# A gated linear recurrence on one core: the key-value product of the next value column moved ahead of the scan of this one

## The chip, the cores and the metric

The kernel runs on one core of one Trainium2 chip. The metric is device time of one execution in microseconds (us), the median of several runs. A core has TensorE (PE, matrix products into PSUM), VectorE (DVE), ScalarE (ACT), GpSimd (POOL), SyncE (SP, which issues DMAs) and 16 DMA engines. Each engine works through a list of its own, in order, and the lists meet at semaphores: an instruction that waits holds up everything behind it on its engine.

## The reference, cut to what matters

The whole is a layer norm, a gated linear attention block with its own gated MLP and residual, another layer norm and a mixture of experts (top 2 of 8). x has 4 batches of 512 tokens with 256 columns. The change touches the recurrence of the attention block: 16 heads, key width 8, value width 16.

```python
q = xn @ Wq;  k = xn @ Wk * scaling;  v = xn @ Wv;  g = xn @ Wg + bg
gk = log_sigmoid(xn @ Wkg1 @ Wkg2 + bkg2) / 16.0
def step(S, inp):                       # over the tokens of a batch
    qt, kt, vt, gt = inp
    S = S * exp(gt)[..., None] + kt[..., None] * vt[..., None, :]
    ot = einsum('bhk,bhkd->bhd', qt, S)
    return S, ot
o = groupnorm_per_head(o);  x = x + (silu(g) * o) @ Wo
x = x + silu(xn2 @ W1) * (xn2 @ W3) @ W2     # xn2 = rmsnorm(x)
...
logits = xf @ gate_w + gate_b;  top 2 experts of each token, softmax over the two
out = sum over the chosen experts of alpha_e * score * (gelu(xf @ w1 + b1) @ w2 + b2)
```

## The kernel before, in words

**Layout.** In the recurrence the 128 partitions are 16 heads by 8 key columns, and the free dimension is the 512 tokens of one batch. The state for one value column d (0 to 15, `HD` = 16) is then one tile of 128 x 512, and the recurrence over tokens is one scan instruction. A batch has 16 such steps, called step d here; 4 batches make 64.

**One step d of the recurrence**, over four engines:

- spread(d), TensorE, `spread_v`, L709 and L710: two matmuls copy value column d of every head to the 8 partitions of that head, into the PSUM tile `ring[d % 2]`. It waits (L703) until the product of step d-2 has read that tile.
- product(d), VectorE, first half of `scan`, L1274: `kv[d % 2] = ring * k_sb`. It waits for the spread (L1269) and for the scan of step d-2, which read the same `kv` buffer (L1273).
- scan(d), VectorE, second half of `scan`, L1277: `state[d % 2]`, from `decay` and `kv`. It waits for product(d) (L1275) and for the query of step d-2 (L1276).
- query(d), POOL, L533: `qs[d % 8] = state * q_sb`, after scan(d).
- For every fourth step, d = 3, 7, 11, 15, the key sum (`sum_keys`, L724, four matmuls on TensorE) adds up the keys of four queries. For other d the function returns at once.

**The order of the work** is written out by hand, engine by engine. Four batches follow one another, shifted against each other:

1. Batch 0 alone: TensorE runs spread(d) and then `sum_keys(0, d - 2)` for each d (L881 to L888); VectorE runs its 16 steps, with weight splits after steps 6 and 9, the layer norm of batch 1 after steps 11 and 12 (`attn_stats`, `attn_norm`) and `attn_split(1)` after step 14. TensorE turns batch 1 (`zn_turn`) ahead of spread(15) and starts its projections (`attn_first`) behind it.
2. `between(routed, projected, attended)`, once after each batch: the batch just scanned is projected out, normed and enters its MLP (projected); the batch before it is routed to experts (routed: `residual`, `route_norm`, `route_x3`, `choose`, `place`); the next batch gets its q, k, v and gates and the first four of its steps, 0 to 3 (attended). The first call has no routed batch, the last one no attended batch.
3. `scan_and_mlp`: steps 4 to 15 (`LEAD` = 4) of the next batch beside MLP blocks 1 to 5 of the batch before. In step d TensorE runs `spread_v`, `sum_keys(d - 2)` and `ffn_step(d - 2)`, which is `mlp_up`, or `mlp_gate` with the `mlp_down` of the block before. VectorE runs `scan` and, in every second step, `mlp` (L1311 prod, L1313 hT), with ScalarE's SiLU (L1078) ahead of it and ScalarE's cast (L1082) in its middle.

Parts 2 and 3 run for batches 1 and 2 inside a hardware loop (`Fori`, L893 and L1503), where semaphore waits go against registers and some waits are followed by a semaphore increment (`settled`, L377); batch 3 has its steps 4 to 15 behind the loop, unrolled. The first `between` stands ahead of the loop.

In `between` the order on TensorE is: gates, spread(0), spread(1), `mlp_in` (transposes), spread(2), then with a routed batch `x3_turn` and `gate`, then `ffn_step(0)` (waits for VectorE's `mlp_split`), spread(3), `ffn_step(1)`, and with a routed batch `slots`. On VectorE it is: `first_sum`, `route_norm`, step 0, `route_x3`, step 1, `mlp_split`, step 2, `choose` (first instruction L1349), `mlp(projected, 0)`, step 3, `place`. On ScalarE `score` (waits for `choose`), then a load of its function table and the SiLU of MLP block 0 stand behind one another.

Behind all this (from about 400 us of the span) comes the expert stage, which the change does not touch.

Of the kernel before, what the change touches and what calls it, by code (L numbers as in the profile page):

```python
# [18 lines left out]
def build(nc, x, Wq, Wk, Wkg1, Wkg2, bkg2, Wv, Wg, bg, Wo, ln1_w, ln2_w, W1, W3, W2,  # L19
# [5 lines left out]
    HD = D // H  # L25
# [34 lines left out]
    with ExitStack() as ctx:  # L60
# [6 lines left out]
        def sem(name):  # L67
            return ctx.enter_context(nc.semaphore(name))
# [197 lines left out]
        decay_ready = sem("decay_ready")  # L266
# [101 lines left out]
        def only(b, n):  # L368

            return isinstance(b, int) and b == n  # L370

        def late(eng, s, v):

            if not (isinstance(v, int) and v <= 0):
                settled(eng, s, v)
# [256 lines left out]
        def _(pe):  # L632
# [4 lines left out]
            def zn_turn(b):  # L637

                pe.wait_ge(zn_ready, TT * (b + 1))
                for kb in range(KB):  # L640

                    if not (isinstance(b, int) and b <= 1):
                        pe.wait_ge([act1_ready, prod_ready][kb], MB * (b - 1))
                    for t in range(TT):
                        last = nc.tensor.transpose(up_ps[kb][:, t * P:(t + 1) * P], zn[:, t, kb * P:(kb + 1) * P], ident[:])
                    last.then_inc(znT_ps, 1)

            def attn_first(b):

                pe.wait_ge(znT_lo, KB * (b + 1))  # L650
                if only(b, 0):
                    pe.wait_ge(w_attn, 2)
                for kb in range(KB):
                    last = product(up_ps[0][:], [w[:, kb].rearrange("p r c -> p (r c)") for w in wkg1],
                                   [z[:, kb, :] for z in znT], kb == 0, kb == KB - 1)
                last.then_inc(kg1_ps, 1)

            def attn_in(b, projected=None):
                for kb in range(KB):
                    last = product(up_ps[1][:], [w[:, 0, kb, :] for w in wqk], [z[:, kb, :] for z in znT],  # L660
                                   kb == 0, kb == KB - 1)
                last.then_inc(q_ps, 1)
                if projected is not None:
                    head_var(projected)
                pe.wait_ge(kg1_ready, b + 1)
                pe.wait_ge(ld_small, 16)
                nc.tensor.matmul(up_ps[0][:], wkg2[:], kg1_sb[:], start=True, stop=True).then_inc(z_ps, 1)
                pe.wait_ge(q_ready, b + 1)
                for kb in range(KB):
                    last = product(up_ps[1][:], [w[:, 1, kb, :] for w in wqk], [z[:, kb, :] for z in znT],  # L670
                                   kb == 0, kb == KB - 1)
                last.then_inc(k_ps, 1)

            def values(b):
                for m in range(2):
                    if m == 0:
                        pe.wait_ge(z_min, b + 1)
                        if only(b, 0):
                            pe.wait_ge(w_attn, 3)
                    else:  # L680
                        pe.wait_ge(k_ready, b + 1)
                    for kb in range(KB):
                        last = product(up_ps[m][:],
                                       [w[:, kb, m * DB:(m + 1) * DB, :].rearrange("p d h -> p (d h)") for w in wv],
                                       [z[:, kb, :] for z in znT], kb == 0, kb == KB - 1)
                    last.then_inc(v_ps, 1)
# [12 lines left out]
            def spread_v(b, d):  # L699
                if d < 2:  # L700
                    late(pe, kv_ready, HD * b)
                else:
                    pe.wait_ge(kv_ready, HD * b + d - 1)  # L703
                if d == 0:
                    late(pe, gn_ln, b)
                    if only(b, 0):
                        pe.wait_ge(spread_ready, 4)
                m, j = divmod(ORDER[d], DB)
                nc.tensor.matmul(ring[d % 2][:], spread[:, j, :], vT[0][:, m, :], start=True, stop=False)  # L709
                nc.tensor.matmul(ring[d % 2][:], spread[:, j, :], vT[1][:, m, :],  # L710
                                 start=False, stop=True).then_inc(vrep_ps, 1)

            def sum_keys(b, d):

                if d % 4 != 3:
                    return
                m, e = divmod(d // 4, 2)
                pe.wait_ge(qs_ready, HD * b + d + 1)
                if d == 3:
                    late(pe, o_gated, 2 * b)  # L720
                    late(pe, o_squared, 2 * b)
                    late(pe, logits_read, b - 1)
                for j in range(4):
                    last = nc.tensor.matmul(oT_ps[m][2 * H * j:2 * H * (j + 1), :], pick[:, e, :], qs[(d - 3 + j) % QS][:],  # L724
                                            start=e == 0, stop=e == 1)
                last.then_inc(qs_used, 1)

            def head_var(b):

                pe.wait_ge(o_squared, 2 * (b + 1))  # L730
                pe.wait_ge(kv_ready, HD * (b + 1))
                for m in range(2):
                    last = nc.tensor.matmul(ring[0][:], same_head[:].rearrange("p q h -> p (q h)"), oT_sq[:, m, :],  # L733
                                            start=m == 0, stop=m == 1)
                last.then_inc(var_ps, 1)
# [83 lines left out]
            def ffn_step(b, step):  # L819

                f = step // 2
                if f < MB:
                    if step % 2 == 0:
                        mlp_up(b, f)
                    else:
                        mlp_gate(b, f)
                        if f >= 1:
                            mlp_down(b, f - 1)
                elif step == 2 * MB:
                    mlp_down(b, MB - 1)  # L830

            def scan_and_mlp(b, attended):

                for d in range(LEAD, HD):
                    spread_v(b + 1, d)
                    sum_keys(b + 1, d - 2)
                    ffn_step(b, d - LEAD + 2)
                    if attended is not None:
                        if d == HD - 2:
                            zn_turn(attended)  # L840
                        elif d == HD - 1:
                            attn_first(attended)
                sum_keys(b + 1, HD - 2)

            def between(routed, projected, attended):

                sum_keys(projected, HD - 1)
                if attended is not None:
                    attn_in(attended, projected)
                    values(attended)  # L850
                else:
                    head_var(projected)
                out_proj(projected)
                if attended is not None:
                    gates(attended)
                    spread_v(attended, 0)
                    spread_v(attended, 1)
                mlp_in(projected)
                if attended is not None:
                    spread_v(attended, 2)  # L860
                if routed is not None:
                    x3_turn(routed)
                    gate(routed)
                pe.wait_ge(zn2T_lo, KB * (projected + 1))
                ffn_step(projected, 0)
                if attended is not None:
                    sum_keys(attended, 0)
                    spread_v(attended, 3)
                ffn_step(projected, 1)
                if attended is not None:  # L870
                    sum_keys(attended, 1)
                if routed is not None:
                    slots(routed)

# [340 lines left out]
        def _(dve):  # L1215
# [48 lines left out]
                    dve.wait_ge(v_hi, 2 * b + m + 1)  # L1264
                    V.tensor_tensor(vT[1][:, m, :], up_ps[m][:], vT[0][:, m, :].bitcast(F32), ALU.subtract).then_inc(v_lo, 1)

            def scan(b, d):
                n = HD * b + d
                dve.wait_ge(vrep_ps, n + 1)  # L1269
                if d == 0:  # L1270
                    dve.wait_ge(k_ready, b + 1)
                    dve.wait_ge(decay_ready, b + 1)
                late(dve, state_ready, n - 1)  # L1273
                V.tensor_tensor(kv[d % 2][:], ring[d % 2][:], k_sb[:], ALU.mult).then_inc(kv_ready, 1)  # L1274
                dve.wait_ge(kv_ready, n + 1)  # L1275
                late(dve, qs_ready, n - 1)  # L1276
                V.tensor_tensor_scan(state[d % 2][:], decay[:], kv[d % 2][:], 0.0, ALU.mult, ALU.add).then_inc(state_ready, 1)  # L1277
# [384 lines left out]
```

## Time and profile before

| | us |
|---|---|
| median of 3 runs | 713.6 |
| the three runs | 713.33, 713.60, 719.42 |
| the profiled execution | 718.2 |
| its span | 716.1 |
| VectorE busy in the span | 421.0 (59%) |
| TensorE busy | 537.7 (75%) |
| POOL busy | 298.0 (42%) |
| ScalarE busy | 278.2 (39%) |
| mean granted TensorE clock (of 2.4 GHz) | 0.846 |

Times in the profile are counted from the start of the span. The recurrence takes the stretch from about 31 to 344 us, the rest of the last batch and the expert stage what follows. A busy share is an average over stages, so the prediction reads stretches. In a timeline row the first number is the start, the second the duration; `x8` says that eight instructions were merged; a bracket at the end says how long the engine was idle before and who ended that. Where TensorE runs matmuls one behind the other their modelled durations overlap.

### The profile page before, as it was taken

Reading aid. Unit: us, or ns where it says so; the run is one execution under the profiler, and the core shown is the slowest. Engines: PE = TensorE matmul, PEld = TensorE weight load, DVE = VectorE, ACT = ScalarE, POOL = GpSimd, SP = SyncE. Lnnn points to the kernel's source line nnn. Section 1 sums busy time; section 2 is a strip of 40 time slices with the busy share of each in tenths; the row PEclk is TensorE's granted clock in tenths of the full one; section 3 lists DMA queues with packets and bytes.
Section 4 is the critical chain, followed back from the end, with each engine's and each line's share of the span. In section 5 each row is a group of like instructions: output and inputs, shape, how many; then the busy total and the mean of one; then the engine's idle time right before and its main releaser. Section 6 shows DMA issues by size and latency. Waiting matters only on the chain.

```text
span 716.1 us, 10116 instructions
## 1 busy us (share of the span) xinstructions
PE 537.7 (75%) x3266; PEld 444.9 (62%) x3266; DVE 421.0 (59%) x738; ACT 278.2 (39%) x494; POOL 298.0 (42%) x258
## 2 busy tenths in 40 slices
PE   1845777969787697887679505999999996899940
PEld 1512355745655456565368404999999996899940
DVE  4699556875678846798345423534553455757430
ACT  2621261144421435212154104555654565666430
POOL 3054214330137511276115044254656565565644
PEclk9955587988879879799679656999999999999985
DMA  6400000100110000100040413222342345454321
GB/s 209 173 0 1 0 30 30 31 0 30 59 59 1 0 29 29 59 1 1 29 146 2 143 57 103 74 44 44 93 103 46 42 99 155 140 158 96 46 40 20
DMA packets 31694, 43.43 MB, mean 61 GB/s; under 512 B 5653, under 2 KB 26154, under 8 KB 31530
## 3 DMA queue, kind: packets, MB, share of 16 engines
q1 hardware_dynamic: 22282, 32.39, 13.2%
q0 software_dynamic: 9376, 10.57, 8.5%
q8 instruction: 21, 0.34, 0.2%
q14 instruction: 15, 0.12, 0.1%
HBM read 29.90 MB, written 10.16 MB: 56 GB/s over the span
## 4 chain that ended last, share of the span: by engine, by line
issue 26%; PE 25%; DVE 16%; DMA 12%; POOL 11%; ACT 7%; POOLq 1%; DVEq 1%; SPq 1%; ACTq 0%
DMA out_dram<-y_out,row_out 11%; PE up_ps L364 4%; POOL landing L591 4%; DVE kv L1274 4%; PE up_ps L365 3%; PE up_ps L366 3%; DVE state L1277 3%; POOL qs L533 3%; POOL row_in L588 3%; PE res_ps L742 2%; PE mix_ps L800 2%; DVE prod L1311 2%; PE mix_ps L724 2%; PE ring L733 1%; ACT hT L1082 1%
## 5 line engine op out<-in xcount | busy, mean ns | idle before, releaser
L533 POOL TENSOR_TENSOR qs<-state,q_sb 128x512 f32<-128x512 f32 x64 | 86.6, 1355 | 216.0 <-DVE state L1277 213.8
L604 POOL DMA_INDIRECT out_dram<-y_out,row_out x42 | 84.5, 2012 | 41.6 <-DVE y_out L1605 33.1
L1277 DVE TENSOR_TENSOR_SCAN state<-decay,kv 128x512 f32<-128x512 f32 x64 | 93.3, 1457 | 6.7 <-DVE kv L1274 5.6
L1188 ACT CAST hidT<-hid 128x1024 fp32r<-128x1024 f32 x42 | 42.1, 1053 | 65.3 <-PE res_ps L366 60.7
L541 POOL DMA_INDIRECT routing_table<-record,where x32 | 41.0, 1281 | 49.7 <-DVE where L1408 42.8
L364 PE MATMUL up_ps<-xT,ew 128*128 128x256 f32 x168 | 50.3, 300 | 14.1 <-DVE xT L1576 13.3
L591 POOL DMA_INDIRECT landing<-normed_rows,row_in x48 | 49.6, 1033 | 25.8 <-POOL row_in L588 17.2
L1082 ACT CAST hT<-prod 128x512 fp32r<-128x512 f32 x24 | 14.9, 620 | 116.7 <-DVE prod L1311 116.7
L1590 DVE TENSOR_TENSOR hidT<-hid,hidT 128x1024 fp32r<-128x1024 f32 x42 | 49.5, 1221 | 11.5 <-ACT hidT L1188 11.5
L364 PE MATMUL ring<-ew,hidT 128*128 128x256 f32 x168 | 48.6, 289 | 2.7 <-DVE hidT L1590 2.7
L365 PE MATMUL up_ps<-xT,ew 128*128 128x256 f32 x168 | 49.3, 294 | 0.0
L366 PE MATMUL up_ps<-xT,ew 128*128 128x256 f32 x168 | 49.2, 293 | 0.0
L1274 DVE TENSOR_TENSOR kv<-ring,k_sb 128x512 f32<-128x512 f32 x64 | 43.2, 675 | 7.8 <-PE ring L710 7.2
L724 PE MATMUL mix_ps<-qs,pick 128*32 128x512 f32 x128 | 24.7, 854 | 30.3 <-POOL qs L533 28.6
L365 PE MATMUL ring<-ew,hidT 128*128 128x256 f32 x168 | 46.8, 279 | 0.0
L366 PE MATMUL ring<-ew,hidT 128*128 128x256 f32 x168 | 46.8, 279 | 0.0
L366 PE MATMUL mix_ps<-xT,ew 128*128 128x256 f32 x168 | 46.7, 278 | 0.0
L364 PE MATMUL mix_ps<-xT,ew 128*128 128x256 f32 x168 | 46.7, 278 | 0.0
L365 PE MATMUL mix_ps<-xT,ew 128*128 128x256 f32 x168 | 46.6, 277 | 0.0
L364 PE MATMUL up_ps<-zn2T,w 128*128 128x512 f32 x96 | 44.8, 467 | 1.1 <-DVE zn2T L1304 0.7
L364 PEld LDWEIGHTS up_ps<-xT,ew 128*128 128x128 f32 x168 | 34.7, 206 | 15.5 <-issue 15.5
L709 PE MATMUL ring<-vT,spread 128*128 128x512 f32 x64 | 32.7, 511 | 14.0 <-DVE kv L1274 14.0
(238 smaller groups left out, 1576.0 us busy)
## 6 DMA issues: line engine op xcount, KB each, us to landing
raw_e<-in_L_ffn_fc_w_dram SPq DMA_DIRECT2D x16, 1024.0 KB, 5.8
xin<-in_L_attn_x_dram SPq DMA_DIRECT2D x4, 512.0 KB, 3.5
y_keep<-y SPq DMA_DIRECT2D x4, 512.0 KB, 2.9
x_keep<-xin SPq DMA_DIRECT2D x4, 512.0 KB, 2.9
out_dram<-x SPq DMA_DIRECT2D x4, 512.0 KB, 2.9
normed_rows<-x SPq DMA_DIRECT2D x4, 512.0 KB, 2.9
raw<-in_L_attn_W_dram SPq DMA_DIRECT2D x2, 704.0 KB, 7.7
b_bc<-in_L_ffn_fc_b_dram SPq DMA_DIRECT2D x1, 1024.0 KB, 10.0
```

What stands on the lines that cost most here:

```text
L364: nc.tensor.matmul(dst, a[0], b[0], start=start, stop=False, **kw)
L365: nc.tensor.matmul(dst, a[0], b[1], start=False, stop=False, **kw)
L366: return nc.tensor.matmul(dst, a[1], b[0], start=False, stop=stop, **kw)
L533: nc.gpsimd.tensor_tensor(qs[d % QS][:], state[d % 2][:], q_sb[:], ALU.mult).then_inc(qs_ready, 1)
L541: nc.gpsimd.indirect_dma_start(out=table_dram, out_offset=bass.IndirectOffsetOnAxis(ap=where[:, k, t:t + 1], axis=0), in_=record[:, k, t, ...
L591: nc.gpsimd.indirect_dma_start(out=landing[:, h, :], out_offset=None, in_=normed_dram, in_offset=bass.IndirectOffsetOnAxis(ap=row_in[:, h: ...
L604: nc.gpsimd.indirect_dma_start(out=out_rows, out_offset=bass.IndirectOffsetOnAxis(ap=row_out[:, h:h + 1], axis=0), in_=y_out[:, h, :], in_ ...
L724: last = nc.tensor.matmul(oT_ps[m][2 * H * j:2 * H * (j + 1), :], pick[:, e, :], qs[(d - 3 + j) % QS][:], start=e == 0, stop=e == 1)
L1188: nc.scalar.copy(hidT[0][:, fs, :], hid[:, fs, :]).then_inc(hid_hi, 1)
L1274: V.tensor_tensor(kv[d % 2][:], ring[d % 2][:], k_sb[:], ALU.mult).then_inc(kv_ready, 1)
L1277: V.tensor_tensor_scan(state[d % 2][:], decay[:], kv[d % 2][:], 0.0, ALU.mult, ALU.add).then_inc(state_ready, 1)
L1590: V.tensor_tensor(hidT[1][:, fs, :], hid[:, fs, :], hidT[0][:, fs, :].bitcast(F32), ALU.subtract).then_inc(hid_lo, 1)
```

## The change

On VectorE the product is taken out of `scan` into a function of its own, `key_value`. Step 0 of a batch now runs product(0) and product(1) and then scan(0); step d runs product(d+1) and then scan(d); step 15 runs scan(15) alone. The waits of each instruction stay what they were, except that the wait for `decay_ready` moves from ahead of product(0) to ahead of scan(0).

On TensorE, in `scan_and_mlp`, step d now issues spread(d+1), and step 15 none. In `between` spread(4) is added behind `ffn_step(1)` and ahead of `slots`; the two calls of `sum_keys` that are taken out there (for 0 and 1) issued nothing. The list of batch 0 on TensorE, spreads 0 to 3 of `between`, POOL's, ScalarE's and SyncE's lists are as before.

```diff
             def scan_and_mlp(b, attended):
 
                 for d in range(LEAD, HD):
-                    spread_v(b + 1, d)
+                    if d + 1 < HD:
+                        spread_v(b + 1, d + 1)
                     sum_keys(b + 1, d - 2)
                     ffn_step(b, d - LEAD + 2)
...
                 pe.wait_ge(zn2T_lo, KB * (projected + 1))
                 ffn_step(projected, 0)
                 if attended is not None:
-                    sum_keys(attended, 0)
                     spread_v(attended, 3)
                 ffn_step(projected, 1)
                 if attended is not None:
-                    sum_keys(attended, 1)
+                    spread_v(attended, 4)
                 if routed is not None:
                     slots(routed)
...
-            def scan(b, d):
+            def key_value(b, d):
                 n = HD * b + d
                 dve.wait_ge(vrep_ps, n + 1)
                 if d == 0:
                     dve.wait_ge(k_ready, b + 1)
-                    dve.wait_ge(decay_ready, b + 1)
                 late(dve, state_ready, n - 1)
                 V.tensor_tensor(kv[d % 2][:], ring[d % 2][:], k_sb[:], ALU.mult).then_inc(kv_ready, 1)
+
+            def scan(b, d):
+                n = HD * b + d
+                if d == 0:
+                    key_value(b, 0)
+                if d + 1 < HD:
+                    key_value(b, d + 1)
+                if d == 0:
+                    dve.wait_ge(decay_ready, b + 1)
                 dve.wait_ge(kv_ready, n + 1)
                 late(dve, qs_ready, n - 1)
                 V.tensor_tensor_scan(state[d % 2][:], decay[:], kv[d % 2][:], 0.0, ALU.mult, ALU.add).then_inc(state_ready, 1)
```

## Rows read from the trace of the kernel before

**Rows 1.** Busy times by stretch: stretch, length, PE, PEld, DVE, ACT, POOL, PEclk, DMA.

```profile
30.00:78.00 48.00, 26.14 (x74) 11.85 (x72) 46.11 (x54) 11.65 (x17) 22.79 (x16) 0.59 0.02 7
...
210.00:257.00 47.00, 35.43 (x169) 26.86 (x169) 38.13 (x52) 12.21 (x20) 25.58 (x19) 0.83 0.05 17
```

**Rows 2.** What VectorE waited for, whole span: us in total, times, longest.

```profile
DVE kv L1274 <- PE ring L710: 7.2, 5, 2.5
...
DVE state L1277 <- DVE kv L1274: 5.6, 32, 0.2
```

**Rows 3.** Timeline, batch 0, steps 4 to 6: start, duration, engine, line, instruction.

```profile
41.96 1.93 PE L724 MATMUL mix_ps<-qs,pick 128*32 128x512 f32 x8 [1.96 <-POOL qs L533]
42.91 0.66 DVE L1274 TENSOR_TENSOR kv<-ring,k_sb 128x512 f32<-128x512 f32 x1
43.07 1.27 POOL L533 TENSOR_TENSOR qs<-state,q_sb 128x512 f32<-128x512 f32 x1 [1.16 <-DVE state L1277]
43.60 1.82 DVE L1277 TENSOR_TENSOR_SCAN state<-decay,kv 128x512 f32<-128x512 f32 x1
...
44.42 0.63 PE L710 MATMUL ring<-vT,spread 128*128 128x512 f32 x1
...
45.20 0.40 PE L710 MATMUL ring<-vT,spread 128*128 128x512 f32 x1
45.34 0.66 DVE L1274 TENSOR_TENSOR kv<-ring,k_sb 128x512 f32<-128x512 f32 x1
```

**Rows 4.** Timeline, end of batch 0: spread(15) and scan(14).

```profile
71.98 0.63 PE L710 MATMUL ring<-vT,spread 128*128 128x512 f32 x1
72.20 1.82 DVE L1277 TENSOR_TENSOR_SCAN state<-decay,kv 128x512 f32<-128x512 f32 x1
```

**Rows 5.** Timeline, between batches 0 and 1: mlp_split, spread(2), first MLP matmul.

```profile
105.97 1.60 DVE L1304 SCALAR_TENSOR_TENSOR zn2T<-up_ps,cols,zn2T 128x512 fp32r<-128x512 f32 x2 [1.68 <-ACT zn2T L1066]
...
106.28 0.63 PE L710 MATMUL ring<-vT,spread 128*128 128x512 f32 x1
...
107.62 0.80 PE L364 MATMUL up_ps<-zn2T,w 128*128 128x512 f32 x1 [0.71 <-DVE zn2T L1304]
```

**Rows 6.** Timeline, first looped between: scan(2), choose, spreads(2) and (3), MLP block 0.

```profile
190.91 0.63 PE L710 MATMUL ring<-vT,spread 128*128 128x512 f32 x1
...
194.57 1.23 DVE L1277 TENSOR_TENSOR_SCAN state<-decay,kv 128x512 f32<-128x512 f32 x1 [0.17 <-DVE kv L1274]
...
195.17 0.67 PE L364 MATMUL up_ps<-zn2T,w 128*128 128x512 f32 x1
...
195.72 0.17 DVE L1349 TENSOR_TENSOR logit<-mix_ps,gb_bc 128x32 f32<-128x32 f32 x1
...
198.20 0.63 PE L710 MATMUL ring<-vT,spread 128*128 128x512 f32 x1
...
198.83 0.60 ACT L1078 ACTIVATE act<-up_ps 128x512 f32<-128x512 f32 x1
...
200.36 0.69 DVE L1311 TENSOR_TENSOR prod<-up_ps,act 128x512 f32<-128x512 f32 x1 [1.94 <-PE up_ps L366]
```

**Rows 7.** Timeline, second looped between: spread(3) and the product of MLP block 0.

```profile
290.71 0.47 PE L710 MATMUL ring<-vT,spread 128*128 128x512 f32 x1
...
292.72 0.69 DVE L1311 TENSOR_TENSOR prod<-up_ps,act 128x512 f32<-128x512 f32 x1 [1.79 <-PE up_ps L366]
```

**Rows 8.** Timeline of VectorE, batch 1: hT of block 1, product(6), scan(6).

```profile
126.12 0.69 DVE L1313 TENSOR_TENSOR hT<-prod,hT 128x512 fp32r<-128x512 f32 x1 [0.69 <-ACT hT L1082]
126.73 0.68 DVE L1274 TENSOR_TENSOR kv<-ring,k_sb 128x512 f32<-128x512 f32 x1
127.59 1.23 DVE L1277 TENSOR_TENSOR_SCAN state<-decay,kv 128x512 f32<-128x512 f32 x1 [0.18 <-DVE kv L1274]
```

**Rows 9.** Timeline, end of batch 1: scan(15) and the key sum behind it.

```profile
164.11 1.22 DVE L1277 TENSOR_TENSOR_SCAN state<-decay,kv 128x512 f32<-128x512 f32 x1 [0.17 <-DVE kv L1274]
...
166.83 1.08 PE L724 MATMUL mix_ps<-qs,pick 128*32 128x512 f32 x4 [0.51 <-POOL qs L533]
```

## The prediction, made before the changed kernel ran

> **What bounds the kernel now.** I began with the busy shares by stretch. In the recurrence of batch 0 (30 to 78 us) VectorE is busy 46.1 of 48 us at a granted TensorE clock of 0.59; in the looped stretch 210 to 257 it is busy 38.1 of 47 [rows 1]. So while the recurrence runs, VectorE sets the pace, and TensorE and GpSimd work in its shadow. Next I read VectorE's waits [rows 2]. The key-value product (L1274) waits for the spread matmul L710 only 5 times in 64, 7.2 us in all: the spreads are nearly always early. The scan (L1277) waits 32 times for the product just before it, 5.6 us together, 0.17 each; 32 is the number of scans in the hardware loop (steps 4 to 15 of batches 1 and 2, 0 to 3 of batches 2 and 3), where waits go against registers.
>
> Then the timeline of batch 0, with the question what one scan lasts. Alone it takes 1.22 to 1.23 us [rows 8, 9], but 1.82 beside a query product on POOL: POOL ran from 43.07 to 44.34 and the scan ended at 45.42, 1.08 later [rows 3]. In a run of scans the period is therefore the one from product to product there, 42.91 to 45.34 or 2.43 us, made of POOL's query and what the scan has left after it; when the scan starts matters little as long as it starts before POOL ends.
>
> **The change, part by part.** The counts stay: 64 products, 64 scans, 64 spreads, no DMA more. What changes is what stands ahead of what on VectorE. Before, scan(d) came after product(d) and spread(d); now it also comes after product(d+1), and so after spread(d+1). The forecast rests on where TensorE issues that spread.
>
> *Gain: the gap between product and scan.* In the loop, product to scan is 0.86 us start to start (126.73 to 127.59), where the next instruction that waits for nothing follows hT after 0.61 (126.12 to 126.73) [rows 8]. Unrolled it is 0.69 (42.91 to 43.60) [rows 3]. The scan now waits for a product that is one instruction old, so I take 0.61: 0.25 saved in the loop, 0.09 unrolled. But the next product now waits for the scan just ahead of it (that scan frees its kv buffer), and where two scans follow one another the second ends 1.08 after POOL anyway. So a group of adjacent scans saves once. By program order these are 6 looped groups after mlp(1) in batch 1 (what comes before hangs on TensorE's gate matmuls), 8 in batch 2 and one in batch 3: 15 x 0.25 = 3.75; unrolled, one in batch 1 and 5 in batch 3: 6 x 0.09 = 0.54. The bounds are 0 (the gap only moves in front of the product) and 0.25 for every one of the 32 looped scans, 8.0 us; I take the groups.
>
> The Trainium skill, VectorE: DVE Perf Modes, section The DRAIN you can't avoid, says that each VectorE instruction flushes its pipeline before the next starts and that a semaphore between them costs nothing extra. By that, nothing is saved here; the rows differ, 0.61 without a wait against 0.69 and 0.86 with one, so I side with the rows.
>
> *Gain: the end of batches 1 and 2.* Product(15) stood behind attn_split and ahead of scan(15), which ran 164.11 to 165.33; TensorE's key sum started at 166.83, released by POOL's query after 0.51 of idleness [rows 9]. Without the product scan(15) starts 0.86 earlier. The key sum then meets the end of attn_first, so it gains 0.5 to 0.7: 2 x 0.6 = 1.2. In batch 3 two scans come to stand together and the port costs what the product gave: 0.
>
> *Loss: batch 0.* TensorE's list for batch 0 is not changed: spread(d), then sum_keys(d-2). At d = 5, 9 and 13 the key sum waits for query(3), (7), (11) and spread(6), (10), (14) queue behind it. Key sum start to the end of spread(6) is 41.96 to 45.05, 3.09 us, and product(6) starts at 45.34: 0.29 of slack [rows 3]. Now product(6) is wanted one scan earlier. Step by step: product(1) ahead of scan(0) delays everything by 0.6 less 0.1, 0.5, up to query(3). TensorE then delivers spread(6) at 45.05 + 0.5 = 45.55. Product(6) starts at 45.6, scan(5) at 46.2, and as POOL is done by then it takes 1.22: it ends at 47.4 instead of 45.42, 2.0 late. The same happens at d = 10, to 3.5 late. At d = 14 attn_norm stands between and covers it. Spread(15) follows zn_turn(1) and was in at 72.61 for a scan(14) that ended at 74.02 [rows 4]; it comes at 72.61 + 3.4 = 76.0, product(15) and scan(14) follow to 77.9, 3.85 late, and scan(15) gets back 0.65 as no product stands ahead of it. Net loss 3.2. The lower bound is 0.2, if TensorE were granted the upper of its two levels, 2.4 instead of 1.2 GHz, there (a spread's second half takes 0.40 instead of 0.63 [rows 3]); the stretch was granted 0.59 on average, and it gets idler, so I keep 3.2.
>
> *Loss: between batches 0 and 1.* Scan(1) now needs spread(2), which TensorE issues after mlp_in, and mlp_split is queued behind scan(1). Spread(2) ends at 106.91. Product(2) 106.96, scan(1) 107.56, mlp_split 108.70, its two halves done at 108.70 + 0.61 + 0.69 = 110.0, first MLP matmul 110.05. It was 107.62, with TensorE idle for mlp_split [rows 5]: 2.4 lost, as nothing covers it. In the two looped betweens x3_turn and gate stand on TensorE ahead of that matmul, which it reaches at 195.17; spread(2) ends at 191.54 there [rows 6], and a handover of 0.15 and the same steps give 194.75. That is covered with 0.4 to spare, so I count nothing.
>
> *Loss: the two looped betweens.* Scan(2) now needs spread(3), which stands behind ffn_step(0); choose is queued behind scan(2), ScalarE's score behind choose, and the table load and the SiLU of MLP block 0 behind score. Spread(3) ends at 198.83 [rows 6]. With a handover of 0.15 (0.05 unrolled in rows 5; a looped wait adds up to 0.17 in rows 8) product(3) starts at 198.98, scan(2) at 199.59, choose's first instruction 1.15 later (194.57 to 195.72) at 200.74. It was 195.72, and the SiLU ended 3.71 after it, at 199.43 [rows 6]; now 204.45. The product prod(0) of the MLP waits for that SiLU: 204.5 instead of 200.36, 4.1 late. From there VectorE has no slack until the batch's last MLP block. The second time spread(3) ends at 291.18; the same 5.52 leads to 296.85 against 292.72 [rows 7]: 4.1. Together 8.2. Bounds: 0 if later idleness swallowed it, 5.1 each (choose's own delay) if nothing in front of prod(0) were idle already.
>
> *Sum.* Lost 3.2 + 2.4 + 8.2 = 13.8; gained 3.75 + 0.54 + 1.2 = 5.5; net +8.3 us. The profiled execution took 718.2 (span 716.1), so 726.5 under the profiler. The median of the runs is 713.6, 4.6 less; the difference carried over gives 721.9. The expert stage behind 400 us only shifts.
>
> **The rivals.** (1) The gap is moved, not removed: the product waits for the scan as the scan waited for it. Then the 4.3 of gaps are not gained: 713.6 + 12.6 = 726.2. For it: product(d+1) does wait for the scan right ahead of it, and a rule of the skill cited above. Against: behind an MLP block that scan is long done. This is also the case in which the change doesn't get ahead of anything. (2) TensorE is granted its upper clock in batch 0: 3.0 of its loss goes, +5.3, 718.9. For it: rows 3 show both levels within 1 us. (3) The other side: the late spread(3) costs nothing because VectorE's later waits take up the delay, as prod(0) already waited 1.94 for TensorE [rows 6], and batch 0 is covered by TensorE alike. Only the gains stay: 713.6 - 5.5 = 708.1. It decides from 4.1 us of slack behind prod(0); in rows 1 the looped stretch has 8.9 us without work on VectorE, but most of that is handovers inside the MLP chain.
>
> **How the numbers follow.** My forecast has 0.62, rival 1 0.14, rival 2 0.16, rival 3 0.05; 0.03 is left for others. A measurement of this kernel tells about 1% (7.1 us) from no change. The forecast, 719.5 to 724.5 by its own terms, passes 720.7 in some seven cases of ten: 0.45, with rival 1 and a fifth of rival 2 0.63 slower; 0.32 within 1%; 0.05 faster. The range takes in rivals 1 and 2 with run spread: 716.5 to 727.0.
>
> **What would show it.** In the changed profile: products waiting for L710 far more than 5 times, at d = 6, 10 and 15 of batch 0 and ahead of scan(1) and scan(2) in each between; logit (L1349) starting right behind a scan that waited some 4 us; prod(0) released by ScalarE's SiLU instead of by TensorE; the 0.17 gaps ahead of L1277 gone and small ones ahead of L1274. If scans in batch 0 end when they did, rival 2 holds; if prod(0) comes on time, the forecast is wrong at its largest term; if L1277 still waits 32 times, rival 1.

## The result, and the profile after

The changed kernel takes 724.7 us (median; 722.7 to 726.2) beside 716.6 for the kernel before on the same chips: ratio 1.0113, 95% interval 1.0084 to 1.0141, so 8.1 us slower. The forecast was 721.9 from 713.6, 8.3 slower. The profiled execution took 725.9 (span 724.0), 7.7 above that of before; the granted clock averaged 0.847 there and 0.846 before.

VectorE's waits first, whole span. Columns as in [rows 2].

```profile
DVE kv L1273 <- PE ring L710: 29.5, 13, 4.2
```

The product (now L1273) waits for its spread 13 times and 29.5 us, where it was 5 times and 7.2 [rows 2]. The scan (now L1285) no longer stands among those that wait for a product. So the change does what it says and pays for it in another wait. Where that wait lies is read from the timeline, place by place. First batch 0, to be held against [rows 3]:

```profile
41.99 1.71 DVE L1285 TENSOR_TENSOR_SCAN state<-decay,kv 128x512 f32<-128x512 f32 x1
42.68 1.94 PE L724 MATMUL mix_ps<-qs,pick 128*32 128x512 f32 x8 [4.18 <-POOL qs L533]
43.79 1.27 POOL L533 TENSOR_TENSOR qs<-state,q_sb 128x512 f32<-128x512 f32 x1 [1.16 <-DVE state L1285]
45.14 0.63 PE L710 MATMUL ring<-vT,spread 128*128 128x512 f32 x1
45.81 0.69 DVE L1273 TENSOR_TENSOR kv<-ring,k_sb 128x512 f32<-128x512 f32 x1 [2.10 <-PE ring L710]
46.42 1.22 DVE L1285 TENSOR_TENSOR_SCAN state<-decay,kv 128x512 f32<-128x512 f32 x1
...
58.44 0.69 DVE L1273 TENSOR_TENSOR kv<-ring,k_sb 128x512 f32<-128x512 f32 x1 [2.10 <-PE ring L710]
...
76.22 0.69 DVE L1273 TENSOR_TENSOR kv<-ring,k_sb 128x512 f32<-128x512 f32 x1 [1.18 <-PE ring L710]
```

The key sum starts at 42.68 when POOL releases it, spread(6) behind it ends at 45.77, product(6) starts at 45.81. Scan(5) at 46.42 runs alone for 1.22, since POOL ended at 45.06. The wait of 2.10 comes again at 58.44 (d = 10) and one of 1.18 at 76.22 (d = 15).

The first between, against [rows 5]:

```profile
107.38 0.63 PE L710 MATMUL ring<-vT,spread 128*128 128x512 f32 x1
108.05 0.69 DVE L1273 TENSOR_TENSOR kv<-ring,k_sb 128x512 f32<-128x512 f32 x1 [3.77 <-PE ring L710]
...
109.79 1.39 DVE L1312 SCALAR_TENSOR_TENSOR zn2T<-up_ps,cols,zn2T 128x512 fp32r<-128x512 f32 x2
...
111.23 0.80 PE L364 MATMUL up_ps<-zn2T,w 128*128 128x512 f32 x1 [3.22 <-DVE zn2T L1312]
```

VectorE stands 3.77 in front of product(2), mlp_split follows scan(1), and TensorE idles 3.22 for it, where it idled 0.71. The first looped between, against [rows 6]:

```profile
199.91 0.63 PE L710 MATMUL ring<-vT,spread 128*128 128x512 f32 x1
...
200.72 0.69 DVE L1273 TENSOR_TENSOR kv<-ring,k_sb 128x512 f32<-128x512 f32 x1 [4.00 <-PE ring L710]
...
201.33 1.21 DVE L1285 TENSOR_TENSOR_SCAN state<-decay,kv 128x512 f32<-128x512 f32 x1
...
202.46 0.17 DVE L1357 TENSOR_TENSOR logit<-mix_ps,gb_bc 128x32 f32<-128x32 f32 x1
...
204.28 1.28 ACT L1078 ACT_TABLE_LOAD   x1
...
206.34 0.69 DVE L1319 TENSOR_TENSOR prod<-up_ps,act 128x512 f32<-128x512 f32 x1 [1.18 <-ACT act L1078]
```

This is the chain of the forecast: spread(3) ends at 200.54, then product(3), scan(2), choose (logit), the score, the table load, the SiLU, and prod(0), which ScalarE now releases instead of TensorE [rows 6]. The second between has the same chain, 4.17 of waiting and prod(0) at 300.55 [rows 7]:

```profile
294.94 0.69 DVE L1273 TENSOR_TENSOR kv<-ring,k_sb 128x512 f32<-128x512 f32 x1 [4.17 <-PE ring L710]
...
300.55 0.69 DVE L1319 TENSOR_TENSOR prod<-up_ps,act 128x512 f32<-128x512 f32 x1 [1.16 <-ACT act L1078]
```

The gain is in the loop, against [rows 8]: product and scan of batch 1 behind an MLP block.

```profile
138.09 0.68 DVE L1273 TENSOR_TENSOR kv<-ring,k_sb 128x512 f32<-128x512 f32 x1
138.69 1.22 DVE L1285 TENSOR_TENSOR_SCAN state<-decay,kv 128x512 f32<-128x512 f32 x1
140.04 0.69 DVE L1273 TENSOR_TENSOR kv<-ring,k_sb 128x512 f32<-128x512 f32 x1
140.65 1.72 DVE L1285 TENSOR_TENSOR_SCAN state<-decay,kv 128x512 f32<-128x512 f32 x1
```

Product to scan is 0.60 instead of 0.86. A gap of 0.13 now stands behind the first scan (139.91 to 140.04), but the scan behind it lasts 1.72 beside POOL, so it costs little.

To see what these places are worth, I lay both timelines side by side: the start of the same VectorE instruction after, less before. A loss shows as a step up, a gain as a step down.

| instruction of VectorE | shift, us | step, us | forecast of the step |
|---|---|---|---|
| first product, batch 0 | +0.26 | | |
| low part of the MLP weight W2, behind batch 0 | +3.29 | +3.0 batch 0 | +3.2 |
| product(0), batch 1 | +1.95 | -1.3 projections | none |
| mlp_split, first between | +3.82 | +1.9 | +2.7 (+2.4 at the matmul behind it) |
| prod(1), batch 1 | +2.92 | -0.9 | -0.1 |
| prod(5), batch 1 | +2.36 | -0.6 gap | -1.5 |
| product(0), batch 2 | +2.70 | +0.3 end of batch 1 | -0.6 |
| prod(0), looped between | +5.98 | +3.3 | +4.1 |
| prod(1), batch 2 | +5.76 | -0.2 | -0.5 |
| prod(5), batch 2 | +3.66 | -2.1 gap | -1.5 |
| product(0), batch 3 | +3.41 | -0.3 end of batch 2 | -0.6 |
| prod(0), looped between | +7.83 | +4.4 | +4.1 |
| prod(5), batch 3 | +6.72 | -1.1 | -0.7 |
| head gate, batch 3 | +5.94 | -0.8 | 0 |

So the recurrence ends 5.9 late. The steps of -0.9 in batch 1 and -0.8 at the end of batch 3, forecast as 0.1 and nothing, belong to TensorE's sooner spreads: with these alone (an experiment below) the two stretches last 10.04 and 10.26 us, with the whole change 10.08 and 10.20, before 10.88 and 10.98. The span is 7.9 longer. Of the other 2, 0.7 arise in the rest of the last batch (its last routing instruction, L1408 before, starts at 415.27 and now at 421.88) and 1.3 behind it, where no edit reaches; that part lasts between 300.6 and 305.8 us in the ten profiles.

### The profile page after: what moved, and what is told of

It is laid out like the page before. It is cut to its first block, busy times and chain, and to the rows that moved or that the text cites. A ratio compares the mean times of both kernels' runs of the same rounds, so it can differ in the third digit from the quotient of the medians.

```text
span 724.0 us, 10120 instructions
## 1 busy us (share of the span) xinstructions
PE 540.1 (75%) x3266; PEld 446.7 (62%) x3266; DVE 414.3 (57%) x738; ACT 278.7 (38%) x494; POOL 301.4 (42%) x258
## 4 chain that ended last, share of the span: by engine, by line
PE 21%; issue 18%; DMA 12%; DVE 10%; POOL 10%; ACT 5%; POOLq 1%; DVEq 1%; ACTq 0%
DMA out_dram<-y_out,row_out 11%; POOL landing L591 4%; DVE state L1285 3%; PE up_ps L364 3%; POOL row_in L588 3%; PE up_ps L366 3%; PE up_ps L365 3%; PE res_ps L742 2%; POOL qs L533 2%; PE mix_ps L800 2%; PE mix_ps L724 1%; POOL routing_table L541 1%; DVE y_out L1613 1%; PE ring L733 1%; DVE prod L1319 1%
## 5 line engine op out<-in xcount | busy, mean ns | idle before, releaser
L533 POOL TENSOR_TENSOR qs<-state,q_sb 128x512 f32<-128x512 f32 x64 | 89.3, 1396 | 219.3 <-DVE state L1285 215.0
L1285 DVE TENSOR_TENSOR_SCAN state<-decay,kv 128x512 f32<-128x512 f32 x64 | 89.7, 1402 | 0.0
L1273 DVE TENSOR_TENSOR kv<-ring,k_sb 128x512 f32<-128x512 f32 x64 | 43.6, 686 | 32.8 <-PE ring L710 29.5
L364 PE MATMUL ring<-ew,hidT 128*128 128x256 f32 x168 | 49.4, 294 | 2.7 <-DVE hidT L1598 2.7
L364 PE MATMUL up_ps<-zn2T,w 128*128 128x512 f32 x96 | 45.2, 471 | 4.6 <-DVE zn2T L1312 3.2
L365 PE MATMUL ring<-ew,hidT 128*128 128x256 f32 x168 | 47.5, 283 | 0.0
L366 PE MATMUL ring<-ew,hidT 128*128 128x256 f32 x168 | 47.5, 283 | 0.0
L366 PE MATMUL up_ps<-zn2T,w 128*128 128x512 f32 x96 | 43.2, 450 | 0.0
L365 PE MATMUL up_ps<-zn2T,w 128*128 128x512 f32 x96 | 43.1, 449 | 0.0
```

Source lines behind the costliest of these rows:

```text
L364: nc.tensor.matmul(dst, a[0], b[0], start=start, stop=False, **kw)
L365: nc.tensor.matmul(dst, a[0], b[1], start=False, stop=False, **kw)
L366: return nc.tensor.matmul(dst, a[1], b[0], start=False, stop=stop, **kw)
L533: nc.gpsimd.tensor_tensor(qs[d % QS][:], state[d % 2][:], q_sb[:], ALU.mult).then_inc(qs_ready, 1)
```

## The experiments

My theory was that the whole loss lies in three kinds of place in which a spread comes too late for a product that is now wanted a scan earlier, and that the gap between product and scan is truly gained. Against it stood rival 1 (nothing is gained, the gap only moves) and the possibility that the new TensorE order is what costs. Each experiment has the kernel before on the same chip beside it.

**Batch 0's spreads one step sooner.** On top of the change:

```
-                spread_v(0, d)
+                if d + 1 < HD:
+                    spread_v(0, d + 1)
                 if d >= 2:
                     sum_keys(0, d - 2)
```

with spread_v(0, 0) ahead of the loop.

> The changed kernel with one edit on TensorE: in batch 0 spread(d+1) is issued ahead of the key sum of step d-2, as in the later batches. My theory: the products of steps 6, 10 and 15 then find their spread ready, and the 2.10, 2.10 and 1.18 us for which VectorE waits for L710 there go. VectorE ends batch 0 about 3 us earlier, of which TensorE's clock may take back 1: 2 to 3 us faster than the changed kernel, so +5 to +6 us against the kernel before (it was +8.1). Rival: what ends batch 0 is not VectorE's recurrence (the weight splits behind it, or the port that VectorE shares with POOL); then the waits go and the time stays at +8.

Measured: 721.7 beside 718.1, ratio 1.0063 (1.0035 to 1.0091). VectorE's waits from 30 to 80 us:

```profile
DVE kv L1275 <- PE ring L710: 2.4, 1, 2.4
```

That was 7.8 us in 4 waits in the changed kernel; the one left is the first product's, which stood before too (2.3). Batch 0 ends 0.32 earlier than before instead of 3.3 later. The three waits are thus the whole loss of batch 0, and it is TensorE's old order that makes them.

**Products not ahead in steps 0 to 3 of batches 1 to 3.** On top of the change, with batch 0 as changed; step 4 then makes products 4 and 5:

```
-                if d == 0:
-                    key_value(b, 0)
-                if d + 1 < HD:
+                ahead = only(b, 0) or d >= LEAD
+                if d == 0 or not ahead or (d == LEAD and not only(b, 0)):
+                    key_value(b, d)
+                if ahead and d + 1 < HD:
                     key_value(b, d + 1)
```

> The changed kernel with one edit on VectorE: in steps 0 to 3 of batches 1 to 3 the product stands directly ahead of its own scan again, and step 4 makes products 4 and 5. Batch 0 stays as changed. My theory: the late spreads(2) and (3) of the three betweens no longer hold mlp_split and choose; by the trace of the changed kernel that is 1.8 + 3.3 + 4.4 = 9.5 us at the MLP's first product, so about -1.4 us against the kernel before (-3 to +1). Rival: the loss lies in the order of products and scans inside the run of steps (the product waiting for the scan ahead of it), and the betweens are covered: then it stays at +6 to +8.

Measured: 718.0 beside 718.1, ratio 1.0011 (0.9979 to 1.0043): better than the change, by some 2 us less than expected. The loss of the betweens is gone (prod(0) of batch 2 comes 1.0 later than before, not 6.0, and as late as the batch's first product). But the next block gives some of it back: prod(1) is 3.5 late. TensorE's waits from 100 to 345 us, and its timeline, say why:

```profile
PE ring L709 <- DVE kv L1273: 15.3, 5, 4.6
```

```profile
211.68 1.29 DVE L1273 TENSOR_TENSOR kv<-ring,k_sb 128x512 f32<-128x512 f32 x2 [0.59 <-issue]
212.42 0.79 PE L709 MATMUL ring<-vT,spread 128*128 128x512 f32 x1 [4.62 <-DVE kv L1273]
```

Spread(6), which the change moved ahead, needs the ring tile that product(4) frees (the first of the two merged here); product(4) is back behind step 3 and the routing's `place`, and TensorE stands 4.6 us with the MLP's matmuls queued behind the spread. Taking the product back without the spread makes a new wait.

**Both edits together.**

> Both edits together: the product goes ahead only where its spread is early. My theory: nothing of the loss is left and the gains stay, some 4 to 5 us: -4 us against the kernel before (-2 to -6). By the rule that a semaphore between two VectorE instructions costs nothing (rival 1 of the prediction) it is 0 (-1 to +1).

Measured: 713.9 beside 718.1, ratio 0.9959 (0.9931 to 0.9987). With its losses mended the change is a gain, even with the wait of the last experiment in it (16.5 us in 5 waits here). TensorE's sooner spreads, worth 0.9 and 0.8 in two stretches of the table, are part of that gain, so what the gap is worth is better read from the experiment below that puts it back.

**TensorE's part alone.** The kernel before with the change's spreads one step sooner, and VectorE's order as it was (the first two hunks of the diff).

> The kernel before with the change's TensorE part alone: spread one step sooner, VectorE's order as it was. My theory: TensorE's order costs nothing and brings nothing, as VectorE sets the pace: 0 (-1 to +1) us against the kernel before. Rival: the earlier spread or the spread ahead of the routing matmuls delays the MLP: +2 or more.

Measured: 722.7 beside 718.1, ratio 1.0081 (1.0047 to 1.0115). My expectation was wrong: the sooner spreads are not free, they cost 5.8 us by the ratio, where the whole change costs 8.1. TensorE's waits from 100 to 345 us and its timeline behind the first looped between:

```profile
PE ring L709 <- DVE kv L1274: 32.1, 17, 5.8
```

```profile
214.92 0.69 DVE L1274 TENSOR_TENSOR kv<-ring,k_sb 128x512 f32<-128x512 f32 x1 [0.58 <-issue]
215.66 0.29 PEld L709 LDWEIGHTS ring<-vT,spread 128*128 128x128 f32 x1 [6.28 <-DVE kv L1274]
215.66 0.80 PE L709 MATMUL ring<-vT,spread 128*128 128x512 f32 x1 [5.84 <-DVE kv L1274]
...
221.61 0.69 DVE L1311 TENSOR_TENSOR prod<-up_ps,act 128x512 f32<-128x512 f32 x1 [1.98 <-PE up_ps L366]
```

A spread waits (L703) until the product two columns back has freed its ring tile. Issued a step sooner against products that are not sooner, it stands in TensorE's queue 17 times, 32.1 us, where before it stood 4 times and 3.0, and 3 times and 2.3 in the full change. The row at 215.66 is spread(6), waiting for product(4) behind `place`. In the middle of the loop TensorE's half of the change thus needs VectorE's. VectorE's half with the old spreads was not run, nor was a third ring tile.

**Spreads 2 and 3 ahead of mlp_in.** The change, batch 0's sooner spreads, and:

```
-                    spread_v(attended, 0)
-                    spread_v(attended, 1)
+                    for d in range(4):
+                        spread_v(attended, d)
                 mlp_in(projected)
-                if attended is not None:
-                    spread_v(attended, 2)
```

with the spread(3) further down taken out.

> The changed kernel with the list of batch 0 as in e1_batch0, and in every between spreads(2) and (3) issued right behind spreads(0) and (1), ahead of mlp_in, where TensorE waits 3.77 us for ScalarE anyway; VectorE as changed. My theory: product(2) and product(3) find their spreads ready, mlp_split and choose come on time, and spread(5) has no late product to wait for, which in e2_between and e3_both cost some 2 us in front of the second MLP block of batches 2 and 3. So the whole loss goes and all gains stay: -5 us against the kernel before (-8 to -3), and 1 to 3 us less than e3_both. Rival: the loss in the betweens is the order on VectorE, not the late spread; then it stays near e1_batch0, +3 to +5.

Measured: 712.7 beside 717.8, ratio 0.9933 (0.9894 to 0.9971). VectorE's waits from 30 to 345 us:

```profile
DVE kv L1271 <- PE ring L710: 6.7, 4, 2.5
```

Four waits are left of 13. mlp_split and prod(0) come 3.9 and 5.1 earlier than before in the first and the first looped between. Against the changed kernel the ratios differ by 1.8%, 12.9 us, which the intervals leave open by some 3 us either way; the four losses of the table add up to 12.6. So they are the price of the change, and what is left, 4.8 us faster than before (2.1 to 7.6), is what it gains once its spreads are in time. That the sooner spreads 2 and 3 bring nothing by themselves was not shown, as the kernel before was not run with them; without them, with both edits together, 2.9 us were left.

**Spread(3) alone moved, behind spread(2).** The change, batch 0's sooner spreads, and spread(3) right behind spread(2), both still behind mlp_in.

> As e6_hoist, but only spread(3) is moved, to right behind spread(2), which stays behind mlp_in. My theory: choose comes on time (4.1 us twice in the prediction), the wait of mlp_split in the first between stays (1.8 by the trace of e1_batch0): about 2 us slower than e6_hoist, -3 against the kernel before. If the time is that of e6_hoist, mlp_split's wait cost nothing; if it is that of e1_batch0, the late spread(3) isn't what holds choose.

Measured: 712.3, ratio 0.9942 (0.9911 to 0.9973), not to be told from the last one by time. By the trace the first between still waits:

```profile
103.32 0.69 DVE L1274 TENSOR_TENSOR kv<-ring,k_sb 128x512 f32<-128x512 f32 x1 [4.62 <-PE ring L710]
105.06 1.38 DVE L1313 SCALAR_TENSOR_TENSOR zn2T<-up_ps,cols,zn2T 128x512 fp32r<-128x512 f32 x2
...
106.50 0.79 PE L364 MATMUL up_ps<-zn2T,w 128*128 128x512 f32 x1 [2.36 <-DVE zn2T L1313]
```

mlp_split starts at 105.06 here and at 102.07 with spread(2) moved as well. That is what spread(2) behind mlp_in costs in the first between, 3.0, though the times do not separate the two kernels. By the mark set beforehand an equal time would mean that this wait costs nothing; the trace says otherwise, as the 3.0 are still there at batch 1's head gate (164.63 against 161.64) and 3.5 at batch 3's (339.33 against 335.82). The profiled execution with spread(2) moved lost them behind the recurrence, in the part that no edit reaches: 305.8 us there, the longest of the ten profiles, against 300.6.

**The gap put back.** The last but one kernel (spreads 2 and 3 ahead of mlp_in), with the scan made to wait for the product just issued:

```
-                dve.wait_ge(kv_ready, n + 1)
+                dve.wait_ge(kv_ready, n + (2 if d + 1 < HD else 1))
```

> e6_hoist with one number changed: scan(d) waits for the product right ahead of it, product(d+1), as well as for its own. No work, place or spread moves; only the gap between the two VectorE instructions comes back. My theory (prediction, first gain): 0.25 us for each group of scans in the loop and 0.1 unrolled, 4 us slower than e6_hoist (3 to 5). By the rule that a semaphore between two VectorE instructions costs nothing: no difference (under 1 us).

Measured: 713.6, ratio 0.9978 (0.9934 to 1.0022): 3.2 us slower than without it by the ratios, but the intervals overlap. It is 1.6 us faster than the kernel before, not to be told from nothing, which is about what TensorE's sooner spreads gave in the table (0.9 and 0.8). VectorE's waits from 30 to 345 us show the old row again:

```profile
DVE state L1283 <- DVE kv L1271: 5.0, 28, 0.2
```

From prod(1) to prod(5) the three batches last 29.99, 30.77 and 27.45 us without the wait, and 31.07, 32.78 and 28.08 with it: 3.7 together, where 4 were expected. The product, the scan and their number are the same in both, so by the trace a wait on the instruction just ahead does cost VectorE time in this loop; the times alone don't settle it.

**Something for TensorE to do at the end of a batch.** The kernel with spreads 2 and 3 ahead of mlp_in, and two matmuls into a ring tile behind zn_turn, in the place that spread(15) left. That place has a zn_turn only where another batch follows, so the edit acts in batches 1 and 2 and not in batch 3:

```
                             zn_turn(attended)
+                            pe.wait_ge(kv_ready, HD * (b + 1) + HD - 1)
+                            for half in range(2):
+                                nc.tensor.matmul(ring[0][:], spread[:, 0, :], vT[half][:, 0, :],
+                                                 start=half == 0, stop=half == 1)
```

> e6_hoist with two matmuls put back on TensorE behind zn_turn in batches 1 to 3, where spread(15) stood in the kernel before; their result is read by nobody, and nothing of the work is left out. In the changed kernel the key sum and the projections behind that place ran 0.6 to 1.2 us longer than before, at a lower granted clock, after TensorE had been idle for 1.56 instead of 0.71 us. If the missing matmuls kept the clock up, it is 1 to 2 us faster than e6_hoist; if they did not, the same (within 1 us).

Measured: 711.2, ratio 0.9906 (0.9873 to 0.9939), the lowest of all, faster than both kernels. Against the kernel without the two matmuls it is 1.9 us by the ratios, and the intervals overlap: on time this is inconclusive. In the trace the key sum at the end of batch 1 is shorter, here

```profile
159.31 1.07 PE L724 MATMUL mix_ps<-qs,pick 128*32 128x512 f32 x8 [0.95 <-POOL qs L533]
```

and without them

```profile
160.06 1.33 PE L724 MATMUL mix_ps<-qs,pick 128*32 128x512 f32 x8
```

and from prod(5) to the head gate it is 12.39 against 12.94, 0.55 less. In batch 2 the same stretch is 13.14 against 13.17, so the trace shows the gain once in two places.

## Why the prediction came out, step by step

*Batch 0: right.* Forecast 3.2, measured 3.0, at the three steps named (d = 6, 10, 15), and the first experiment takes all of it away. Rival 2, an upper clock in batch 0, didn't come. The stretch 30 to 78 us after, columns as in [rows 1]:

```profile
30.00:78.00 48.00, 23.39 (x69) 10.00 (x67) 39.86 (x51) 11.89 (x17) 20.77 (x14) 0.61 0.01 2
```

The granted clock is 0.61, where it was 0.59, and VectorE's busy time falls by 6.2 us: its waits for spreads from 30 to 80 us grew from 2.3 to 7.8.

*First between: right in mechanism, its size off by 0.8.* The forecast had mlp_split 2.7 late (105.97 to 108.70) and the matmul behind it 2.4; they came 1.9 and 1.7 late. The chain from spread(2) on ran as forecast (109.79 less 108.01, the spread's end, is 1.78; forecast 108.70 less 106.91, 1.79). What was off is the spread's own end: the eight turn matmuls ahead of it (L753) took 1.97 before and 1.11 after, 0.86 less, at a granted clock of 0.93 instead of 0.50.

*Looped betweens: right in mechanism, 7.7 for 8.2 in sum.* Forecast 4.1 and 4.1, measured 3.3 and 4.4. From the end of spread(3) to prod(0) it was forecast 5.67 (198.83 to 204.5) and measured 5.80 (200.54 to 206.34) and 5.79 in the second. The first came out smaller because TensorE ran the six MLP matmuls ahead of spread(3) faster: from the first of them to the spread's second half 2.04 us (197.87 to 199.91), where it was 3.03 (195.17 to 198.20 [rows 6]), at a granted clock of 0.82 instead of 0.52. In the second between it was 2.98, where it was 3.13. mlp_split cost nothing there, as forecast: TensorE reached its first MLP matmul behind the gate at 197.87 without a wait for it. (The upper bound of 5.1 should read 5.0, from 195.72 to 200.74.)

*The gap: right, its term mis-sized by batch.* Forecast 4.3 in all. The steps from prod(1) to prod(5) give 0.6, 2.1 and 0.4, 3.1 in all, where the forecast's groups of scans in these stretches make 1.5, 1.5 and 0.4. Batch 1 gained 0.9 less, because VectorE now reached a load 2.7 us after its issue (128.95 to 131.69), where it had been 3.4 (125.33 to 128.73), and waited for it:

```profile
132.50 1.41 DVE L1227 BATCH_NORM_STATS2 stats<-xin 128x6 f32<-128x256 f32 x4 [0.81 <-DMA xin<-in_L_attn_x_dram]
```

Of batch 2's 2.1, some 0.5 is a second effect of the gap: the four normalizing instructions of attn_norm took 1.37 us instead of 2.36, as they were through before POOL's query started beside them, and the scan behind them took 1.68 instead of 1.22. This is no chance of one execution: they take 1.37 there in all seven kernels without the wait and 2.34 to 2.36 in the three with it. So the gap itself gave some 1.6 there.

The rule in the Trainium skill, VectorE: DVE Perf Modes, section The DRAIN you can't avoid, by which a semaphore between two VectorE instructions costs nothing extra, rests there on a chain of eight copies. It isn't borne out here: 0.60 from product to scan without the wait, 0.86 with it, and 3.7 us over the three batches when the wait is put back. The measurement decides. Rival 1 falls with the rule, as the scan's 32 waits are gone and what stands in front of the products in their place is small: one wait of 0.5 us in batch 0, and gaps like the 0.13 above.

*End of batches 1 and 2: the step that failed.* "Without the product scan(15) starts 0.86 earlier ... so it gains 0.5 to 0.7: 2 x 0.6 = 1.2." The table has +0.3 and -0.3. Against [rows 9]:

```profile
165.61 1.22 DVE L1285 TENSOR_TENSOR_SCAN state<-decay,kv 128x512 f32<-128x512 f32 x1
165.75 0.80 PE L364 MATMUL up_ps<-znT,wkg 128*128 128x512 f32 x1 [1.56 <-DVE znT L1249]
...
168.61 1.94 PE L724 MATMUL mix_ps<-qs,pick 128*32 128x512 f32 x8
```

Up to the key sum's start the step ran as forecast: the scan came sooner relative to attn_split, the key sum no longer waits for POOL's query, and it starts 2.86 us behind attn_first's first matmul (165.75 to 168.61) instead of 3.44 (163.39 to 166.83), 0.58 sooner, and as much sooner in batch 2. What failed is that the gain didn't last. Spread(15) no longer runs behind zn_turn, so TensorE idles 1.56 ahead of attn_first, where it was 0.71, and then works slower: the key sum takes 1.94 instead of 1.61, the way from the head gate to the log-sigmoid 5.76 instead of 5.15, and in the stretch 165 to 185 us the granted clock is 0.83, where it was 0.93 before and 0.81 with TensorE's part alone. In batch 2 the key sum takes 1.72 instead of 1.24, and the rest as long as before.

The other kernels bear this out. In the eight without that spread, where TensorE idles 1.56 to 1.78 there, the sixteen key sums at the end of batches 1 and 2 take 1.25 to 1.94 us, ten of them 1.93 or 1.94. In the kernel before and in the last experiment, where it idles 0.71, the four take 1.07, 1.24, 1.54 and 1.61. That the idleness is what lowers the clock is argued from this, and the time of the last experiment doesn't settle it.

*Rival 3*, that later waits take up the delay, is out: prod(0) came 3.3 and 4.4 late, and the steps behind them in the table fall by the gap's gain and little more, but for the 0.8 of TensorE's sooner spreads at the end of batch 3.

*The total.* Losses 12.6 for 13.8 forecast, gains some 6.9 for 5.5, of which 1.3 are projections that ran at a higher clock in this execution, 1.7 TensorE's sooner spreads and 0.5 attn_norm, none of them in the sum but for 0.1; what lies behind the head gate of batch 3 added 2. Errors on both sides cancel, which is luck; that the medians differ by 8.1 for 8.3 is closer than the steps deserve.

## What to carry to other kernels

When work of one engine is moved a step ahead, ask of each of its inputs where its producer stands in the other engine's list, and move it too: here the product went ahead in the steps of all four batches and its spread only from step 4 of batches 1 to 3 on, and the few steps without it cost 12.6 us against a gain of about 5, of which the gap itself is some 3. Then look at what is queued behind the moved instruction, since most of the loss was not the recurrence's but that of mlp_split and choose, which only stood behind it. And the reverse holds as well: a producer moved ahead without its consumer waits for the buffer that the consumer frees.

## What the runs showed of the hardware

A wait of VectorE on its own instruction just issued shows as 0.17 us of idleness in the hardware loop of this kernel, and lengthens product to scan, start to start, from 0.60 to 0.86; in its unrolled code it is 0.69. TensorE's granted clock moved single steps of an unchanged list by about 1 us and more: eight turn matmuls took 1.97 us at 0.50 and 1.11 at 0.93, the way from the first of six MLP matmuls to the spread behind them 3.03 at 0.52 and 2.04 at 0.82, and the sixteen small matmuls of the routing gate (L800) in the first looped between 1.95 at 1.00 before and 3.58 at 0.50 in the profile with spreads 2 and 3 ahead of mlp_in, where choose waited 1.81 for them. The scan of 128x512 took 1.22 us alone and mostly 1.7 to 1.9 beside a query of POOL. From batch 0's head gate to the log-sigmoid of batch 1 (L1255), which TensorE's projections fill, it was 6.8 us before, 5.5 after, and 4.9 to 6.6 in the experiments, with no edit to that stretch; the granted clock in it was 0.72 before and 0.91 after. Three of the terms forecast moved by as much as that, so a sum of such terms is no better than about 1 us each.
